# Two homes for lent embedding rows in different chunks, 32 turned indices per load, and weight pieces laid out by the host

## The edit

The last chunk is no longer the only one with lent rows: in a wide pass unit 0 has its lent fields in chunk 7 and unit 1 in chunk 12, each with its own home in `shared` (four rows of eight are lent as before). The fetch for a home begins when the last use of that home is pooled. The two narrow passes use one home each. Row indices for the lent rows are loaded as [sample, column], turned by TensorE and multiplied by the row size, so that one register load takes 32 indices of a column where it took 16 before. GpSimd's narrow passes are unrolled. VectorE pools 27 fields (19 before) of the next wide pass during a wide pass's later matrices. The host lays each weight piece out as [128, columns], and it is loaded in two DMAs where there were four; weights and index loads are placed anew among SyncE's lent rows. `SHARED_END` is the number of fields pooled in a pass up to and with the lent ones of a unit.

```diff
-    LAST = CHUNKS - 1
-    OWN = FIELDS - FPC
+    LENT_CHUNK = {WIDE: (7, CHUNKS - 1), 1: (CHUNKS - 1,)}
     SLOTS = 12
     UNITS = BATCH // P
 
 
-    QUARTERS = 4
-    BANDS = P // QUARTERS
+    LOADED = 32
+    QUARTERS = P // LOADED
+    MOST = [max(some[f] for of in LENT.values() for some in of) for f in range(FPC)]
...
+        return g == LENT_CHUNK[units][u]
+
+    def home_of(p, units, u):
+
+        return u if units == WIDE else p - WIDE_PASSES
+
+
+    OWN = {units: [n for n, (g, u, f) in enumerate(field_order(units)) if not is_lent(units, g, u)]
+           for units in (WIDE, 1)}
+    SHARED_END = [LENT_CHUNK[WIDE][u] * WIDE * FPC + (u + 1) * FPC for u in range(WIDE)]
+    assert NARROW_PASSES == WIDE and all(len(own) % SLOTS == 0 for own in OWN.values())
+
+
+    BASE = WIDE * FIELDS
+
+    def homes_freed(p, units, u):
+
+        if units == WIDE:
+            return fields_before(p, WIDE) + (BASE - WIDE * FIELDS + SHARED_END[u])
+        return BASE + (WIDE_PASSES - 1) * WIDE * FIELDS + SHARED_END[home_of(p, 1, u)]
 
     LATER = sum(r * c for r, c in list(zip(ROWS, COLS))[1:])
 
-    def fields_due(blocks, units):
-        return blocks * 19 * units // (WIDE * LATER)
+
+    DUE = {(WIDE, WIDE): 27, (WIDE, 1): 19, (1, 1): 10}
...
+            q = f * BAG + b
             _, vals = nc.values_load_multi_w_load_instructions(
-                lent_at[f][q:q + 1, bass.ds(start, QUARTERS * lent(units, u, f))], engines=[engine],
+                lent_at[q:q + 1, bass.ds(unit * P + j * LOADED, LOADED)], engines=[engine],
                 min_val=0, max_val=(VOCAB - 1) * ROW_BYTES,
                 skip_runtime_bounds_check_because="every index names a row of the table")
             return vals
 
-        def lent_home(u, f, j, q, b):
-            s = j * BANDS + q
-            return shared[s:s + 1, u, f, b * DIM:(b + 1) * DIM].bitcast(U8)
+        def lent_home(home, f, s, b):
+            return shared[s:s + 1, home, f, b * DIM:(b + 1) * DIM].bitcast(U8)
 
         def row_of(at):
...
-                    if g == LAST:
-
-                        pool.wait_ge(fields_pooled, BASE + fields_before(p, units))
+                    if is_lent(units, g, u):
+                        home = home_of(p, units, u)
+                        pool.wait_ge(fields_pooled, homes_freed(p, units, u))
                         pool.sem_inc(fields_begun, 1)
-                        for b in range(lent(units, u, f), BAG):
-                            column(shared[:, u, f, :], b, idx, u, col + b).then_inc(pool_landed[u][f], 16)
+                        for b in range(LENT[units][u][f], BAG):
+                            column(shared[:, home, f, :], b, idx, u, col + b).then_inc(pool_landed[home][f], 16)
                     else:
 
-                        freed = n - SLOTS + 1 if n >= SLOTS else n - SLOTS + 1 - FPC
-                        if n < SLOTS and units == WIDE:
-                            freed = n - SLOTS + 1 - WIDE * FPC
+                        o = OWN[units].index(n)
+                        freed = (OWN[units][o - SLOTS] if o >= SLOTS else
+                                 OWN[before][o - SLOTS] - before * FIELDS) + 1
                         pool.wait_ge(fields_pooled, fields_before(p, units) + (BASE + freed))
                         pool.sem_inc(fields_begun, 1)
                         for b in range(BAG):
...
-                            due = fields_due(blocks, units)
+                            due = blocks * DUE[units, after_units] // LATER
...
+            for n, (u0, u1, loads) in enumerate(((0, WIDE, WIDE), (WIDE, UNITS, WIDE + 1))):
+                dve.wait_ge((first_lent_loaded, other_lent_loaded)[n], loads * 16)
+                nc.vector.tensor_copy(lent_num[:, u0:u1, :], lent_idx[:, u0:u1, :]).then_inc(lent_num_ready, 1)
+                dve.wait_ge(lent_turned, n + 1)
+                nc.vector.tensor_scalar_mul(
+                    lent_at[:, u0 * P:u1 * P],
+                    first_sum.rearrange("p m n -> p (m n)")[0:FPC * BAG, u0 * P:u1 * P],
+                    float(ROW_BYTES)).then_inc(lent_at_ready, 1)
...
+            def fetch(p, units, u):
+                home = home_of(p, units, u)
+                act.wait_ge(fields_pooled, homes_freed(p, units, u))
                 act.sem_inc(act_fetch_begun, 1)
-                for q, u in product(range(BANDS), range(units)):
-                    at = rows_at(ACT_ENGINE, 1, p, units, u, q)
-                    for n, (j, b) in enumerate(product(range(QUARTERS), range(lent(units, u, 1)))):
-                        act.dma_start(lent_home(u, 1, j, q, b), row_of(at[n])).then_inc(act_landed[u][j], 16)
+                for b, j in product(range(LENT[units][u][1]), range(QUARTERS)):
...
+            fetch(PASSES - 1, 1, 0)
             finish(WIDE_PASSES - 1, WIDE)
-            assert NARROW_PASSES == 2
-            fetch(PASSES - 1, 1)
             finish(PASSES - 2, 1)
             help_last(PASSES - 1)
             finish(PASSES - 1, 1)
...
-                i, r0, r1, c0, c1 = PIECES[j]
-                a, z = (r0 + (r1 - r0) * n // PARTS for n in (part, part + 1))
-                width = (c1 - c0) * P
-                to = weights[:, j % WSLOTS, (a - r0) * width:(z - r0) * width]
-                sp.dma_start(to.rearrange("p (k c) -> p k c", k=z - a),
-                             matrices[i].rearrange("(k p) c -> p k c", p=P)[:, a:z, c0 * P:c1 * P]
+                _, r0, r1, c0, c1 = PIECES[j]
+                a, z = ((r1 - r0) * n // PARTS * (c1 - c0) * P for n in (part, part + 1))
+                sp.dma_start(weights[:, j % WSLOTS, a:z], piece_data[j][:, a:z]
                              ).then_inc(weight_landed[j % WSLOTS], 16)
...
+            def stage(p, units, before, first, last):
+
+
+                halves = sum(LENT[units][u][0] for u in range(units)) * QUARTERS * 2
                 parts = (WSLOTS if before is None else PIECE_COUNT) * PARTS
+                half = loaded = 0
+                for u in range(units):
+                    home = home_of(p, units, u)
+                    sp.wait_ge(fields_pooled, homes_freed(p, units, u))
+                    sp.sem_inc(sp_fetch_begun, 1)
+                    for b, j in product(range(LENT[units][u][0]), range(QUARTERS)):
+                        at = rows_at(SP_ENGINE, 0, units_before(p, units) + u, b, j)
+                        for n in range(LOADED):
+                            sp.dma_start(lent_home(home, 0, j * LOADED + n, b), row_of(at[n])
+                                         ).then_inc(sp_landed[home][j], 16)
+                            if n % (LOADED // 2) < LOADED // 2 - 1:
+                                continue
+                            half += 1
+                            due = int((half / halves - first) / (last - first) * parts + 1e-6)
+                            while loaded < min(parts, due):
+                                if before is None:
+                                    load_part(loaded // PARTS, loaded % PARTS)
+                                else:
+                                    next_part(before, loaded // PARTS, loaded % PARTS)
+                                loaded += 1
+                            if before is not None and half == halves // 4:
+
+                                sp.wait_ge(fields_pooled, fields_before(p, units) + BASE)
+                                load_idx(p, units, 1)
+                            if half == halves * 3 // 4 and not is_last(p):
+                                sp.wait_ge(fields_pooled, fields_before(p, units) + (BASE + IDX_HALF * units * FPC))
+                                load_idx(p + 1, 1 if into_narrow(p) else WIDE, 0)
                 assert loaded == parts
...
+            stage(0, WIDE, None, 0, 0.7)
+            sp.wait_ge(lent_at_ready, 2)
             with sp.Fori(1, WIDE_PASSES - 1) as p:
+                stage(p, WIDE, p - 1, 0.04, 0.64)
+            stage(WIDE_PASSES - 1, WIDE, WIDE_PASSES - 2, 0.04, 0.64)
+            assert NARROW_PASSES == 2
+            stage(PASSES - 2, 1, WIDE_PASSES - 1, 0, 1)
+            stage(PASSES - 1, 1, PASSES - 2, 0.1, 0.65)
...
+    for j, (i, r0, r1, c0, c1) in enumerate(cut_pieces(shapes)):
+        blocks = matrices[i].reshape(-1, 128, shapes[i][1])[r0:r1, :, c0 * 128:c1 * 128]
+        pieces.append(f"piece_{j}")
+        arrays[f"in_piece_{j}"] = np.ascontiguousarray(blocks.transpose(1, 0, 2)).reshape(128, -1)
```

More of the change, by code:

```diff
@@ L4, with blocks_of, cut_pieces, build_rec @@
 from itertools import product
-def build_rec(nc, r_x, table, w1s, b1s, w2s, b2s, lin_w, lin_b, out):
+def blocks_of(shapes):
+    return [r // 128 for r, _ in shapes], [c // 128 for _, c in shapes]
+def cut_pieces(shapes):
+    pieces = []
+    for i, (rs, cs) in enumerate(zip(*blocks_of(shapes))):
+        r_cut, c_cut = (rs + 1) // 2, (cs + 1) // 2
+        pieces += ([(i, 0, r_cut, 0, cs), (i, r_cut, rs, 0, cs)] if i == 0 else
+                   [(i, 0, rs, 0, c_cut), (i, 0, rs, c_cut, cs)])
```

(213 more changed lines are left out.)

10 lines of the change are left out of this document (2 added, 8 removed).

## The computation

```python
pooled = emb_table[x].sum(axis=2)          # x: (2048, 26, 8)
feat = pooled.reshape(x.shape[0], -1)      # (2048, 1664)
for w1, b1, w2, b2 in blocks:              # hidden widths 1024, 1024, 512
    h = jax.nn.relu(feat @ w1 + b1)
    feat = jax.nn.relu(h @ w2 + b2 + feat)
return jax.nn.sigmoid(feat @ lin_w + lin_b)
```

## Where the time went without the edit

| what | value |
|---|---|
| median of 3 runs | 4126.12 us (4124.73 to 4128.4) |
| the profiled execution's own time | 4124.86 us |
| its span | 4123.0 us |
| GpSimd busy | 3020.0 us (73%), 3206 instructions |
| TensorE matmul busy | 2119.0 us (51%) |
| VectorE busy | 806.8 us (20%) |
| mean granted TensorE clock | 0.779 of full speed |
| HBM read | 417.57 MB, 101 GB/s over the span |
| chain that ended last | GpSimd 40%, SyncE queue 30%, issue 20%, TensorE 5%, DMA 4% |

### Its profile

How to read it: one execution, slowest core, us unless ns; L and a number is a source line. 1 busy time by engine, 2 the same in 40 slices (tenths; PEclk the granted TensorE clock), 3 DMA queues, 4 the chain that set the end, 5 groups by cost and what they waited for, 6 DMA issues and landing times.

```text
span 4123.0 us, 61874 instructions
## 1 busy us (share of the span) xinstructions
PE 2119.0 (51%) x9803; PEld 1776.0 (43%) x9803; DVE 806.8 (20%) x1356; ACT 33.4 (1%) x89; POOL 3020.0 (73%) x3206
## 2 busy tenths in 40 slices
PE   0021296513964159541686317843187611996629
PEld 0020285412853048431574216732176411876529
DVE  0111121211212122121221112211122211232211
ACT  0000000000000000000000000000000000000001
POOL 7777777777777777777777777777777777777760
PEclk9965698756987579775897658976598755998769
DMA  3332254532545225452344524444244442556545
GB/s 65 68 70 45 29 153 91 133 69 44 149 87 142 53 65 136 88 148 38 85 126 99 137 29 103 114 111 118 28 126 105 119 96 28 172 145 201 176 124 182
DMA packets 272628, 422.18 MB, mean 102 GB/s; under 512 B 99955, under 2 KB 129988, under 8 KB 272196
## 3 DMA queue, kind: packets, MB, share of 16 engines
q1 hardware_dynamic: 148640, 310.57, 25.5%
q0 software_dynamic: 102400, 105.06, 14.1%
q10 hardware_dynamic: 21156, 2.24, 1.9%
HBM read 417.57 MB, written 0.01 MB: 101 GB/s over the span
## 4 chain that ended last, share of the span: by engine, by line
POOL 40%; SPq 30%; issue 20%; PE 5%; DMA 4%; DVE 1%; POOLq 0%; ACT 0%; DVEq 0%
POOL rows L233 38%; SPq L567 22%; SPq L193 6%; PE sums L432 4%; POOL shared L233 2%; SPq L545 2%; DMA weights<-in_w 2%; PE first_sum L402 1%; DMA rows<-in_emb_table,idx_a 1%; DVE pooled L293 1%; DMA shared<-in_emb_table,idx_b 1%; DMA rows<-in_emb_table,idx_b 0%; PE first_sum L445 0%; POOLq L256 0%; POOLq L257 0%
## 5 line engine op out<-in xcount | busy, mean ns | idle before, releaser
L233 POOL DMA_INDIRECT rows<-in_emb_table,idx_a x1792 | 1690.8, 944 | 549.6 <-issue 545.6
L233 POOL DMA_INDIRECT rows<-in_emb_table,idx_b x1280 | 1207.7, 944 | 390.7 <-issue 388.8
L432 PE MATMUL sums<-hidden,weights 128*128 128x256 f32 (+1 forms) x4680 | 975.8, 369 | 194.4 <-DMA weights<-in_w 194.0
L432 PEld LDWEIGHTS sums<-hidden,weights 128*128 128x128 f32 x4680 | 834.5, 198 | 336.8 <-issue 235.1
L385 PE MATMUL turned<-ident,pooled 128*128 128x128 f32 x208 | 56.8, 363 | 1266.7 <-DVE pooled L293 1216.9
L402 PE MATMUL first_sum<-feat,weights 128*128 128x256 f32 (+1 forms) x1872 | 487.7, 426 | 374.5 <-DVE feat L307 226.6
L293 DVE TENSOR_REDUCE pooled<-rows 128x64 f32<-128x512 f32 x384 | 387.0, 1016 | 1492.5 <-DMA rows<-in_emb_table,idx_b 1241.9
L432 PE MATMUL sums<-feat,weights 128*128 128x256 f32 (+1 forms) x2808 | 576.9, 369 | 144.0 <-DMA weights<-in_w 144.0
L432 PEld LDWEIGHTS sums<-feat,weights 128*128 128x128 f32 x2808 | 506.3, 199 | 213.0 <-issue 149.1
L402 PEld LDWEIGHTS first_sum<-feat,weights 128*128 128x128 f32 x1872 | 397.3, 236 | 445.8 <-issue 195.1
L385 PEld LDWEIGHTS turned<-ident,pooled 128*128 128x128 f32 x208 | 30.8, 175 | 1290.7 <-DVE pooled L293 1233.2
(11 more groups left out here) (17 smaller groups left out, 20.4 us busy)
## 6 DMA issues: line engine op xcount, KB each, us to landing
shared<-in_emb_table SPq DMA_DIRECT2D x8192, 0.2 KB
shared<-in_emb_table ACTq DMA_DIRECT2D x8192, 0.2 KB
weights<-in_w SPq DMA_DIRECT2D x126, 768.0 KB
weights<-in_w SPq DMA_DIRECT2D x63, 1024.0 KB
weights<-in_w SPq DMA_DIRECT2D x72, 896.0 KB
weights<-in_w SPq DMA_DIRECT2D x90, 384.0 KB
rows<-in_emb_table,idx_a POOLq DMA_INDIRECT x1792
weights<-in_w SPq DMA_DIRECT2D x45, 512.0 KB
```

Of the source, the lines that this page charges most:

```text
L233: return pool.indirect_dma_start(out=to[:, at * DIM:(at + 1) * DIM], out_offset=None, in_=table, in_offset=bass.IndirectOffsetOnAxis(ap=id ...
L432: last = nc.tensor.matmul(sums[:, bank, 0:N], block_of(j, k, m), inputs[:, k, 0:N], start=(k == 0), stop=(k == ROWS[i] - 1))
```

## Timing with the edit

The edit hardly moved the run time (+0.25%).

| | before | after |
|---|---|---|
| median | 4125.82 us (13 runs) | 4135.72 us (13 runs, 4133.02 to 4140.4) |
| ratio, 95% interval | | 1.0025 [1.0017, 1.0034] |
| span of the profiled execution | 4123.0 us | 4138.5 us |
| GpSimd's last gather starts | 3999.05 us | 4000.79 us |
| SyncE's last lent row is issued | 4012.99 us | 4028.61 us |

A forecast was written before the change was run, and what follows sets the result against it. GpSimd's gathers were taken to bound the kernel: 3999.05 + 0.95 + 2.52 gives 4002.5 us, last matrices from near 4004.5 us, 106 us behind. Saving 12 to 13 us, less one for colder TensorE: 4126 - 12 = 4114 us, range 4107 to 4121.

The forecast's parts named there:

- GpSimd bounds the kernel almost to its end: GpSimd, nearly whole kernel: 3,200 gathers at 1.25 us make about 4,000 us, and the change leaves their number as it was.
- The feared stall of GpSimd behind late pooling: Seven wide passes: late pooling on VectorE stalls GpSimd 5 us in each, giving 4149 us; chance of slower 0.11.
- The end hangs on lent rows that start late: Kernel's end: the last sums wait for SyncE's lent row landing at 4014.2 us, 14 us after GpSimd is done.
- a home for each narrow pass lets both fetches start up to a pass earlier and end before GpSimd does: Narrow passes: SyncE's and ScalarE's fetches begin up to a pass earlier; GpSimd's last gathered column then ends it at 4002.5 us.
- TensorE's wait of 73 us: Before the change TensorE idles 73.49 us until 3986.81 us, since ScalarE copies turned chunks only after its own fetch.
- Wider weight rows and fewer loads work off the path and count for nothing: Weight and index loading: wider rows and fewer loads do not touch the time, so the term is nothing.
- The sum: 12 us less, 4114 us: Whole kernel: 12 to 13 us less, one taken off for a colder TensorE: 4126 - 12 = 4114 us.
- forecast near 4004.5: Kernel's end: the last chunk's first matrix, at 4017.10 us before, begins near 4004.5 us.
- the last gather's 0.95 us: Kernel's end: GpSimd's last gather, issued at 3999.05 us, takes 0.95 us, added before the time to land.
- the 2.52 us to land: Kernel's end: GpSimd's last gathered column takes 2.52 us to land, added after the gather's 0.95 us, giving 4002.5 us.
- The microsecond taken off for a colder TensorE: Last chunk: TensorE starts colder, so one microsecond is taken off the gain of 12 to 13 us.

## Afterwards

### Why the prediction was wrong

The cause of the slower kernel: SyncE, which issues the lent rows and the weight pieces on one queue, was held up by the new weight DMAs. Its row issues took 386 us longer over the run (2374 against 1988 us). From the third wide pass on it was busy issuing or loading indices for 498 to 504 us of each pass, for which GpSimd gives 500 us, and its last lent row landed at 4029.8 us, where it had been 4014.2 us. With four DMAs for each piece instead of two, and nothing else changed, the kernel took 4110.9 us instead of 4135.7 us. With the weights as in the change, but GpSimd gathering two of SyncE's four lent rows in each narrow pass, it took 4115.7 us: the same but for the 5 us of these gathers.

- *GpSimd bounds the kernel almost to its end.* Right: a gather kept its 944 ns, and the last one started 1.7 us later than before. The feared stall of GpSimd behind late pooling, 5 us in each wide pass, did not come: it waited 3.4 us for pooled fields in the whole run.
- *The end hangs on lent rows that start late; a home for each narrow pass lets both fetches start up to a pass earlier and end before GpSimd does.* Right for ScalarE: its rows of the last pass ended at 3832 us instead of 3976 us, and TensorE's wait of 73 us for it was gone. Wrong for SyncE: its first row of the last pass went out at 3792.5 us, before at 3758.8 us. The last use of the home had been pooled at 3527 us; the queue was not free. SyncE had begun its second pass 60 us ahead of the kernel before (448 against 508 us), but each wide pass from there on took it more than GpSimd's 500 us, so that it reached the first narrow pass at 3501 us (before 3505 us), and that pass took it 291 us (before 254 us).
- *Wider weight rows and fewer loads work off the path and count for nothing.* This is the step that failed; the term was put at nothing without looking at what the queue had to spare. Weight DMAs share the queue with the rows. Two DMAs in the long-run layout made the row issues 386 us longer over the run, and the weight issues 19 us longer though half as many, against 80 us that the larger index loads saved. In the kernel before, the queue had 385 us of waits in it; a path with that little to spare in 4,100 us is not off the path for a change that loads it.
- *The sum: 12 us less, 4114 us.* Right at its end once the queue is relieved. With four DMAs for each piece GpSimd's last column landed at 3999.20 + 2.36 = 4001.6 us, the last chunk's first matrix began at 4003.5 us (forecast near 4004.5), and the time was 4110.9 us, 13 us below the kernel before. Part of this closeness is luck. The sum counted the last gather's 0.95 us twice, because the 2.52 us to land, read from a gather that started at 3000.12 us, already run from that start. The microsecond taken off for a colder TensorE was not needed: the first 16 matmuls of the last chunk took 3.79 us and the 752 behind them 84.8 us, in the kernel before as in this run. And SyncE's rows were out at 3979 us for another reason than the forecast one: in that run its last pass began at 3753.8 us, only 5 us sooner than in the kernel before, because in the pass before it waited 62 us, mostly for pieces that TensorE still used. It took 225 us instead of 254 us, with 119 us of row issues instead of 140 and 31 us of index loads instead of 38. The earlier start with the old 254 us would have ended near 4008 us, an estimate from these numbers, and behind GpSimd.

Shown is that the two edits of the weight DMAs together fill SyncE's time, and that undoing either is enough: with four DMAs for a piece, with two DMAs that read the matrices strided as before, and with both undone the kernel took 4110.9, 4110.9 and 4110.2 us. The size of the DMAs alone does not do it. Whether runs of 12 to 14 KB alone would is open, since four DMAs halve the runs as well. Also open is by what rule the queue stalls, and why a weight issue itself becomes slow.

### What to carry to other kernels

When a change frees a buffer earlier, ask also whether the queue that would use it is free: add up that queue's issue times and waits over one period of the bounding engine, and treat a queue with a tenth to spare (here 453 of 500 us were taken) as on the path. Many small DMAs and few large ones on one issuing engine share its time; making the large ones fewer and larger can cost the small ones more than it saves. Near such a limit effects do not add up: any one of three reliefs here (four weight DMAs for a piece instead of two, the weights' layout of before with its short runs, two lent rows fewer for SyncE in each narrow pass) gave back 20 to 25 us, and the first two together 26 us.

### What the runs showed of the hardware

- A row of 256 bytes is issued in 228 ns (median of 8,192). In the kernel after, 159 issues that came within 40 rows behind a weight DMA took over 1 us, and 82 of these were the 12th to 14th row behind it; half of the 82 ended 9 to 11.5 us after that DMA was issued, the others between 6 and 20 us. With four DMAs of half the size in the same layout there were 50 such issues, most of them the 9th to 14th row. In the weights' layout of before it was the first and second row instead (48 of 62 with two DMAs, 22 of 28 with four). The kernel after, then the run with four DMAs (min/median/max ns):

```profile
L593 SPq DMA_DIRECT2D shared<-in_emb_table x8192: 224/228/10862, 7.8 to 4028.6; - x200
L494 ACTq DMA_DIRECT2D shared<-in_emb_table x8192: 222/228/8916, 8.1 to 3832.3; - x200
```

```profile
L593 SPq DMA_DIRECT2D shared<-in_emb_table x8192: 224/228/4209, 7.9 to 3978.8; - x200
L494 ACTq DMA_DIRECT2D shared<-in_emb_table x8192: 222/228/3311, 8.1 to 3723.4; - x200
```

- ScalarE issues no weights, and yet its rows stalled with them: the part of each row issue above 300 ns added up to 380 us in the kernel after, 122 us in the kernel before, 112 us with four DMAs for a piece and 61 us with two DMAs in the layout of before. In the kernel after 127 of its row issues took over 1 us, and 120 of these began within 25 us behind a weight issue of SyncE, as 62% of all its rows did. The Trainium skill, "DMA: Bandwidth & Descriptors", section "Issuing engines are not separate DMA queues", says that DMAs of all issuing engines run on the same 16 engines and interleave. These stalls agree with it, but no run shows that they come from the 16 engines. The section adds that the time to initiate a DMA is usually small beside the DMA itself. For one row that holds here, 0.23 us of issue against 1.18 us until the last row landed; but rows overlap in flight, and the issues of 8,192 of them took SyncE 2374 us of 4138.5 us in the kernel after.
- Longer runs moved faster, but little: weight packets of over 8 KB went at 22.7 bytes per ns of a DMA engine's time in the kernel after, those of 2 to 4 KB at 20.2 in the kernel before, and at 21.7 and 21.0 in the changed kernel with the layout of before in two and in four DMAs. The queue's share of 16 engines' span fell from 25.5% to 23.4%.
- A register load of 32 indices took 2.07 us, one of 16 took 1.19 us (means over the run): 65 and 74 ns for an index.
